# Cross-attention kernel: context and projection weights loaded in turned form

## The diff under test

The host side lays out `ctx_t`, `wq_t`, `wk_t`, `wv_t` and `rhs_t` as turned copies; the untransposed context is loaded too. The kernel drops the on-chip transposes of these (the `ct` side work, `turn_weights`, one of the two `rhs` pieces) and the copies out of PSUM behind them. The fp16 parts of the context are made from `cT32` in SBUF. Where a schedule would have an odd number of uses, a `none` entry without TensorE work fills the bank's count. The loads are reordered, with waits between them, and the prologue's order on all engines changes.

```diff
-CT = [(0, 0, "ct", 0), (0, 1, "ct", 1), (1, 0, "ct", 2)]
+CT_AT = {(0, 0): 0, (0, 1): 1, (1, 0): 2}
-FIRST = in_order(RHS, CT, G, M_LATE, MAXES, MROW)
-ODD = in_order(UT, CT, MAXES, MROW)
-EVEN = in_order(OUT, UT, CT, MAXES, MROW)
+FIRST = in_order(RHS, G, M_LATE, MAXES, MROW, FIRST_UP)
+ODD = in_order(UT, MAXES, MROW, ODD_UP)
+EVEN = in_order(OUT, UT, MAXES, MROW, EVEN_UP)
...
             sp.dma_start(x_in[:, 0], x_dram[:, 0]).then_inc(x_loaded, 16)
+            sp.dma_start(wkT[:, :, :], wk_t).then_inc(wk_loaded, 16)
+            sp.dma_start(cT32[:, 0], ctx_t[0]).then_inc(cT_loaded[0], 16)
+            sp.wait_ge(wk_loaded, 16)
             sp.dma_start(x_in[:, 1:NP], x_dram[:, 1:NP]).then_inc(x_rest_loaded, 16)
+            sp.wait_ge(cT_loaded[0], 16)
             sp.dma_start(c32[:, 0], c_dram[0]).then_inc(c_loaded[0], 16)
-            sp.dma_start(wv[:, :], w_v).then_inc(wv_loaded, 16)
+            sp.wait_ge(wvT_zeroed, 1)
...
+                sp.dma_start(wvT[part, odd::2, :], wv_odd[odd]).then_inc(wv_loaded, 16)
+            sp.dma_start(wo[:, :, :], w_out.rearrange("(b p) n -> p b n", p=128)).then_inc(wo_loaded, 16)
...
+            sp.dma_start(cT32[:, 1], ctx_t[1]).then_inc(cT_loaded[1], 16)
             sp.dma_start(c32[:, 1], c_dram[1]).then_inc(c_loaded[1], 16)
...
-                sp.wait_ge(ct_full, NC * (b - 1))
+                sp.wait_ge(ct_lo_done, NC * (b - 1))
+                sp.dma_start(cT32[:, b % 2], ctx_t[b]).then_inc(cT_loaded[b % 2], 16)
...
# TensorE, prologue
-            pe.wait_ge(const_ready, 1)
             pe.wait_ge(wq_loaded, 16)
-            for half in range(2):
-                for i in range(4):
-                    mm = turn_weights(wq, pc[:, half], D, 4 * half + i, i)
-                mm.then_inc(w_full, 1)
             pe.wait_ge(wk_loaded, 16)
...
+            for h in range(HG):
+                product_g(h)
+            pe.wait_ge(const_ready, 1)
             turn_x(0).then_inc(xnT_full, 1)
-            for k in (0, 1):
-                transpose_c(pro, k, k)
...
-            for h in range(H):
+            for h in range(HG, H):
                 product_g(h)
-                if h == HG - 1:
-                    transpose_c(pro, 2, 2)
...
# ScalarE
+            act.dma_start(wqT[:, :, :], wq_t).then_inc(wq_loaded, 16)
+            def ct_hi(s, c):
+                n2, cols = (s.t0 + 1) % 2, slice(c * CW, (c + 1) * CW)
+                if c == 0:
+                    at_least(act, cT_loaded[n2], s.times(8, 24 if not n2 else 16))
+                act.activation(cT_hi[0:DC, n2, cols], cT32[:, n2, cols], ACT.Copy).then_inc(ct_hi_done, 1)
# VectorE
+            def ct_lo(s, c):
...
                 dve.wait_ge(ct_hi_done, s.times(NC, NC + c + 1))
-                dve.tensor_tensor(cT_lo[:, n2, cols], side[0:DC, k % 2, 0:CW], cT_hi[0:DC, n2, cols],
-                                  ALU.subtract).then_inc(side_free[k % 2], 1)
+                dve.tensor_tensor(cT_lo[:, n2, cols], cT32[:, n2, cols], cT_hi[0:DC, n2, cols],
+                                  ALU.subtract).then_inc(ct_lo_done, 1)
...
+            def use_up(s, k, m):
+                dve.memset(unused[:, m:m + 1], 0.0).then_inc(side_free[k % 2], 1)
...
# VectorE, prologue, behind ln_apply(0)
-            dve.wait_ge(x_rest_loaded, 16)
-            ln_moments([1, 2, 3], 3)
-            copy_weights(2, wqT[:, 4:8, :], pc[:, 1], D)
-            copy_weights(4, wkT[:, 4:8, :], pc[:, 3], DC)
             pro = Prologue()
             low_xnT(1, scores[:, 0], slice(0, PAIR))
+            low_g(0)
+            low_g(1)
+            low_g(2)
+            low_g(3)
+            dve.wait_ge(x_rest_loaded, 16)
+            ln_moments([1, 2, 3], 3)
+            ct_lo(pro, 0)
+            g_lo_half(pro, 0, 0)
             dve.wait_ge(ln_rstd, 2)
             for p in range(1, NP):
                 ln_apply(p)
...
+            ct_lo(pro, 1)
+            ct_lo(pro, 2)
```

More of the change, by code:

```diff
@@ L78 @@
 UT = [(4, 0, "ut", 0), (5, 0, "ut", 1)]
-RHS = [(4, 0, "rhs", 0), (6, 0, "rhs", 1)]
+RHS = [(6, 0, "rhs", 0)]
+RHS_AT = (4, 0)
 OUT = [(5, 1, "out", 0), (6, 0, "out", 1), (11, 0, "ft", 0), (11, 2, "fm", 0)]
@@ L84 @@
 MROW = [(9, 0, "mrow", 0), (11, 1, "mrow", 1)]
+ODD_UP = [(11, 1, "none", 0)]
+EVEN_UP = [(11, 0, "none", 0)]
+FIRST_UP = [(11, 0, "none", 0), (11, 0, "none", 1)]
 MROW_AFTER = [3 * NC + 2, NR * NC - 1]
@@ L101, in prepare @@
 def prepare():
-    yield from (("ct", 0), ("ct", 1), ("ct", 2), ("g", 0), ("g", 1))
+    yield from (("g", 0), ("g", 1))
     for m in range(NR * NC):
@@ L201, in at, with build @@
     return [(k, what, m) for k, (what, m, jj, a) in enumerate(schedule) if (jj, a) == (j, place)]
-def build(nc, x, ctx_kv, w_q, w_k, w_v, w_out, b_out, rhs, out):
+def build(nc, x, ctx_kv, ctx_t, wq_t, wk_t, wv_t, w_out, b_out, rhs_t, out):
     with ExitStack() as stack:
@@ L236, in build @@
         bias = sb("bias", [PAIR, D], F32)
-        rhs_in = sb("rhs_in", [D, D], F32)
+        rhsT = sb("rhsT", [D, D], F32)
         rhsT_q = sb("rhsT_q", [D, D], F32)
@@ L262, in build @@
         c32 = sb("c32", [KP, 2, NT, DC], F32)
+        cT32 = sb("cT32", [DC, 2, KV], F32)
         cn = sb("cn", [KP, 2, NT, CN + 1], F16)
@@ L284, in build @@
         row_sc = sb("row_sc", [PAIR, 3], F32)
+        unused = sb("unused", [128, 2], F32)
         q_a = sb("q_a", [PAIR, D], F32)
@@ L300, in build @@
         c_loaded = [sem("c_loaded_even"), sem("c_loaded_odd")]
+        cT_loaded = [sem("cT_loaded_even"), sem("cT_loaded_odd")]
         out_stored = sem("out_stored")
@@ L317, in build @@
         pc_done = sem("pc_done")
-        ct_full, g_full = sem("ct_full"), sem("g_full")
+        g_full = sem("g_full")
         grest_full, grest_copied, grest_lo_done = sem("grest_full"), sem("grest_copied"), sem("grest_lo_done")
@@ L330, in build @@
         exp_done = sem("exp_done")
-        ct_hi_done, g_hi_done = sem("ct_hi_done"), sem("g_hi_done")
+        ct_hi_done, ct_lo_done, g_hi_done = sem("ct_hi_done"), sem("ct_lo_done"), sem("g_hi_done")
         c_hi_done = sem("c_hi_done")
@@ L379, in _ @@
             sp.dma_start(x_in[:, 0], x_dram[:, 0]).then_inc(x_loaded, 16)
+            sp.dma_start(wkT[:, :, :], wk_t).then_inc(wk_loaded, 16)
+            sp.dma_start(cT32[:, 0], ctx_t[0]).then_inc(cT_loaded[0], 16)
+            sp.wait_ge(wk_loaded, 16)
             sp.dma_start(x_in[:, 1:NP], x_dram[:, 1:NP]).then_inc(x_rest_loaded, 16)
+            sp.wait_ge(cT_loaded[0], 16)
             sp.dma_start(c32[:, 0], c_dram[0]).then_inc(c_loaded[0], 16)
-            sp.dma_start(wv[:, :], w_v).then_inc(wv_loaded, 16)
+            sp.wait_ge(wvT_zeroed, 1)
+            wv_odd = wv_t.rearrange("(b two) p c -> two p b c", two=2)
+            for odd in (0, 1):
+                part = slice(DH * odd, DH * odd + DH)
+                sp.dma_start(wvT[part, odd::2, :], wv_odd[odd]).then_inc(wv_loaded, 16)
+            sp.dma_start(wo[:, :, :], w_out.rearrange("(b p) n -> p b n", p=128)).then_inc(wo_loaded, 16)
+            sp.dma_start(bias[:, :], b_out.rearrange("(a n) -> a n", a=1).to_broadcast([PAIR, D]))\
+                .then_inc(bias_loaded, 16)
+            sp.dma_start(cT32[:, 1], ctx_t[1]).then_inc(cT_loaded[1], 16)
             sp.dma_start(c32[:, 1], c_dram[1]).then_inc(c_loaded[1], 16)
-            sp.dma_start(rhs_in[:, :], rhs).then_inc(rhs_loaded, 16)
+            sp.dma_start(rhsT[:, :], rhs_t).then_inc(rhs_loaded, 16)
             for b in range(2, B):
-                sp.wait_ge(ct_full, NC * (b - 1))
+                sp.wait_ge(ct_lo_done, NC * (b - 1))
+                sp.dma_start(cT32[:, b % 2], ctx_t[b]).then_inc(cT_loaded[b % 2], 16)
                 sp.wait_ge(c_lo_done, b - 1)
@@ L407, in side_bank @@
                 return side[:, k % 2]
[L409 to L419, removed]
             def make_g(s, k, half):
@@ L515, in rhs_work, with nothing @@
                 bank = side_bank(s, k)
[L516 to L527, removed]
+                pe.wait_ge(rhs_step, 7)
+                pe.transpose(bank[:, 0:D // 2].bitcast(F16), rhsT_i[:, :], ident16[:, :])
+                pe.matmul(bank[0:PAIR, D:2 * D], ones[:, :], rhs_diag[:, :], start=True, stop=True)\
+                    .then_inc(rhs_full, 1)
+            def nothing(s, k, m):
+                pass
+            WORK = {"g": make_g, "m": make_m, "max": first_pass, "mrow": turn_max, "ut": turn_u,
+                    "out": project_out, "ft": turn_q, "fm": linear, "rhs": rhs_work, "none": nothing}
             def side_work(s, j, place):
@@ L545, in second_pass @@
                     pe.wait_ge(side_free[km % 2], s.freed(km % 2) - later)
+                    pe.wait_ge(ct_lo_done, s.times(NC, NC))
                     if s.t0 >= 2:
@@ L597, in step @@
                         p_times_c(s, NT - LAG + j, -1)
-            def turn_weights(w, bank, rows, block, i):
-                return pe.transpose(bank[:, i * rows:(i + 1) * rows], w[:, block * 128:(block + 1) * 128],
```

(138 more changed lines are left out.)

16 lines of the change are left out of this document (1 added, 15 removed).

## The computation

```python
# x (8, 56, 128), ctx (8, 1500, 96); 16 heads of 64; w_q (128, 1024), w_k, w_v (96, 1024), w_out (1024, 128)
x = x + xattn(layernorm(x), ctx)    # softmax(q k^T / 8) v over the 1500 context rows, then @ w_out + b_out
x = x + ffn(layernorm(x), rhs)      # int8: rows of lhs and columns of rhs scaled by absmax/127, rounded, multiplied
```

## The kernel as it stood

| | |
|---|---|
| time, 3 runs | 329.13 us median (326.94 to 332.58) |
| the profiled execution: its span | 329.5 us |
| TensorE matmul, weight load | busy 308.1 us (94%), 240.7 us (73%) |
| VectorE | 242.5 us (74%) |
| ScalarE, GpSimd | 160.2 us (49%), 165.0 us (50%) |
| the chain that ended last | PE 73%, DVE 14%, issue 6%, DMA 4%, ACT 1% |
| moved by DMA | 7.30 MB |

### Its profile

How to read it: one execution, slowest core, us unless ns; L and a number is a source line. 1 busy time by engine, 2 the same in 40 slices (tenths; PEclk the granted TensorE clock), 3 DMA queues, 4 the chain that set the end, 5 groups by cost and what they waited for, 6 DMA issues and landing times.

```text
span 329.5 us, 8049 instructions
## 1 busy us (share of the span) xinstructions
PE 308.1 (94%) x2818; PEld 240.7 (73%) x2818; DVE 242.5 (74%) x457; ACT 160.2 (49%) x319; POOL 165.0 (50%) x172
## 2 busy tenths in 40 slices
PE   7399999699999999999899989999899989999995
PEld 6297687478767777768676877687678776778895
DVE  4456978986788676887887687868985879776464
ACT  2148976245554554346544652456345623456510
POOL 4114467565764576445844593457545745442200
PEclk9757999999999999999999999999999999999999
DMA  7510010100010001000010001000000000000000
GB/s 200 153 55 0 3 66 7 70 2 0 3 54 18 4 2 60 12 2 7 10 60 0 0 8 62 0 7 0 0 0 0 0 0 0 0 8 3 2 0 9
DMA packets 3732, 7.30 MB, mean 22 GB/s; under 512 B 232, under 2 KB 2392, under 8 KB 3712
## 3 DMA queue, kind: packets, MB, share of 16 engines
q1 hardware_dynamic: 2288, 5.53, 5.2%
q10 hardware_dynamic: 1424, 1.50, 1.9%
HBM read 6.80 MB, written 0.23 MB: 21 GB/s over the span
## 4 chain that ended last, share of the span: by engine, by line
PE 73%; DVE 14%; issue 6%; DMA 4%; ACT 1%; POOL 0%; SPq 0%; POOLq 0%; DVEq 0%
PE pc L576 14%; PE scores L551 10%; PE scores L552 9%; PE scores L553 9%; PE side L466 9%; PE pc L578 7%; DVE maxes L859 6%; DVE prob_lo L1019 4%; DMA c<-in_ctx 4%; PE side L417 4%; PE side L474 1%; ACT uT_hi L743 1%; PE side L483 1%; DVE uT_lo L893 1%; PE side L495 1%
## 5 line engine op out<-in xcount | busy, mean ns | idle before, releaser
L1128 POOL TENSOR_TENSOR prob_lo<-prob 125x448 f16<-125x448 f32 x118 | 112.8, 964 | 120.6 <-ACT prob L764 120.5
L764 ACT ACTIVATE prob<-scores 125x448 f32<-125x448 f32 x192 | 102.9, 544 | 91.5 <-PE scores L553 88.8
L859 DVE TENSOR_REDUCE maxes<-side 128x1 f32<-128x500 f32 x168 | 110.7, 673 | 12.7 <-PE side L466 8.1
L576 PE MATMUL pc<-cn,prob 125*128 125x193 f16 x672 | 95.7, 247 | 0.0
L578 PE MATMUL pc<-cn,prob_lo 125*128 125x97 f16 x672 | 91.9, 207 | 0.0
L576 PEld LDWEIGHTS pc<-cn,prob 125*128 125x128 bf16 x672 | 65.5, 98 | 8.1 <-issue 2.0
L578 PEld LDWEIGHTS pc<-cn,prob_lo 125*128 125x128 f16 x672 | 65.7, 98 | 7.4
L551 PE MATMUL scores<-g_lo,cT_hi 97*125 (+1 forms) x192 | 69.2, 361 | 0.1
L466 PE MATMUL side<-cT_hi,g_hi 96*128 96x500 f16 x168 | 63.4, 377 | 5.4 <-DVE maxes L859 5.1
L552 PE MATMUL scores<-g_hi,cT_lo 96*125 (+1 forms) x192 | 67.8, 353 | 0.0
L553 PE MATMUL scores<-g_hi,cT_hi 96*125 (+1 forms) x192 | 67.2, 350 | 0.0
(11 more groups left out here) (129 smaller groups left out, 335.5 us busy)
## 6 DMA issues: line engine op xcount, KB each, us to landing
c<-in_ctx SPq DMA_DIRECT2D x8, 562.5 KB
wq<-in_L_xattn_w_q ACTq DMA_DIRECT2D x1, 512.0 KB, 4.6
wo<-in_L_xattn_w_out ACTq DMA_DIRECT2D x1, 512.0 KB, 18.8
wk<-in_L_xattn_w_k ACTq DMA_DIRECT2D x1, 384.0 KB, 6.2
wv<-in_L_xattn_w_v SPq DMA_DIRECT2D x1, 384.0 KB, 13.0
out_y<-y SPq DMA_DIRECT2D x4, 56.0 KB, 1.6
x_in<-in_x SPq DMA_DIRECT2D x1, 168.0 KB, 6.6
rhs_in<-in_L_ffn_rhs SPq DMA_DIRECT2D x1, 64.0 KB, 17.6
```

The source lines that it names most:

```text
L576: pe.matmul(acc, prob_hi[:, j % NPB, rows], cn[:, b2, j, 0:CN], start=(j == 0 and r < 4), stop=False, skip_group_check=True)
L764: act.activation(prob[:, j % NPB, half * HALF:(half + 1) * HALF], scores[0:KP, half, 0:HALF], ACT.Exp).then_inc(exp_done, 1)
L859: dve.tensor_reduce(maxes[:, m // NC, m % NC:m % NC + 1], side[:, k % 2, 0:CW], AX.X, ALU.max).then_inc(side_free[k % 2], 1)
L1128: pool.tensor_tensor(prob_lo[:, j % NPB, cols], prob[:, j % NPB, cols], prob_hi[:, j % NPB, cols], ALU.subtract).then_inc(lo_pool, 1)
```

## A guess before measuring

The prediction took a load and the work queued behind it to bound the first 27 us, then TensorE (32.18 us busy of 33 in one loop step); 329.1 - 8 - 9 + 1 = 313 us, range 306 to 321.

## Measured

Faster: a run takes 3.0% less time than it did.

| | before | after |
|---|---|---|
| median | 330.86 us (4 runs, 326.94 to 333.6) | 318.24 us (4 runs, 315.86 to 319.41) |
| ratio | | 0.9703, 95% interval 0.9616 to 0.9789: faster |
| the profiled execution | span 329.5 us | 315.86 us, span 314.0 us |
| VectorE, ScalarE, GpSimd busy | 242.5, 160.2, 165.0 us | 244.4, 155.9, 167.7 us |
| moved by DMA | 7.30 MB | 11.89 MB |

The medians are 12.6 us apart. The ratio amounts to some 10 us, because it is taken against the two shorter of the four runs before (326.94 and 329.13 us); over all its runs here the kernel before repeats near 326.6 us and again at 330 to 334 us, and its profile is of one of those longer runs.

A forecast was written before the change was run, and what follows sets the result against it.

The forecast's parts named there:

- 8 us from the prologue: Prologue: weight products no longer wait for the context or weight transposes; first row-maximum product at about 18.5 us, not 26.72.
- 9 us from the context transposes in seven steps: Steps: 12 context transposes leave TensorE, three runs of 0.43 us on the chain, 1.3 us a step.
- 1 us given back by the rhs quantisation: Quantisation of rhs, now read from SBUF: may cost 1 us once.
- the loads in by 8 to 9 us: Prologue: x, both weights and turned context, about 1.5 MB, estimated at 200 GB/s to be in by then.
- the first row-maximum product at 18.5 us: Prologue: remaining order kept, transposes gone, new serial vector-queue steps giving some back; first maximum at about 18.5 us.
- 1.9 us of context transposes: Prologue, 15.91 to 26.72 us: about 1.9 us of context transposes said to fall away, beside 1.5 us of value-weight transposes.
- VectorE would not refill the gap: Loop steps: the removed transposes stand in the stretch without maxima, so VectorE should not take back the 1.3 us.
- strongest counter-case: Steps: three SBUF-only low-part subtractions growing from 0.68 to 1.85 us delay accumulator release, 3.5 us a step, ending at 337 us.

## Review

### Why the prediction was only partly right

The prediction said 313 us (306 to 321) from 329.1: 8 us from the prologue, 9 us from the context transposes in seven steps, 1 us given back by the rhs quantisation. Measured: 330.86 to 318.24 us in the medians, 12.6 us, and a ratio of 0.9703 (0.9616 to 0.9789), some 10 us. Faster as forecast, by less than forecast. The two profiled runs differ by 15.5 us, close to the 16 of the sum, but there two errors cancel, which is luck: the prologue gave 10.4 us where 8 were counted, and the steps gave 5.1 where 9 less 1 were counted.

The main cause of the gain between the two profiled runs is the prologue. Without the context's load and the transposes ahead of them the weight products start at 5.68 us, and the last row maxima of batch 0 end at 31.72 us and not at 42.10: 10.4 of the 15.5 us. The loop gives 6.0 us more (34.81 to 33.80 us a step, six steps), and step 0 takes 0.9 us back. Over all traces here the prologue ends at 41.57 to 42.33 us in the kernel before and at 31.72 to 33.86 us in the changed one and its variants. Against the runs of the kernel before near 326.6 us the medians are only some 8 us apart; as the loop step is 34.80 to 34.81 us in every trace of that kernel, an estimate would give the loop the larger part there, but no trace is of such a run.

**The prologue: right in size, its cause mostly missed.** The prediction counted removed transposes and the load that no longer stands ahead: the loads in by 8 to 9 us, then what is left of the old order, and the first row-maximum product at 18.5 us. The turned key weights were in at 5.55 us, and the first maximum ran at 15.40 us. From the start of the weight products to it the forecast had some 10 us and the trace 9.7, but with other contents. The forecast took out 1.9 us of context transposes where the stretch it started from, 15.91 to 26.72 us, held only 1.0 us of them (8 of the 12 stood ahead of it). And it did not price the granted clock, at which the same products took 1.96 us before (clock 0.50) and 1.11 us after (clock 1.00):

```profile
18.87 1.96 PE pc L615 x16
```

```profile
7.17 1.11 PE pc L614 x16
```

In the kernel before, TensorE sat idle 5.6 us for the context and then worked at clock 0.50 from 14 to 27 us. With 27 filler products in that idle time, and nothing else changed, the kernel before ends its prologue at 35.67 us at full clock: 5.9 to 6.7 us less can be had there without loading anything in turned form. That the change had all its gain from the clock is not shown; its own prologue still has half clock (0.57 between 14 and 20 us), and ends 4 us earlier than the filler's.

```profile
14.00:20.00 6.00, 5.97 (x35) 3.91 (x34) 3.60 (x7) 2.76 (x8) 0.00 (x0) 0.57 0.89 199
```

Between 8 and 14 us, without and with the filler: in the unchanged kernel (third trace) TensorE was busy 0.59 us of 6, and the next 13 us went at 0.50; with the filler it was busy 5.70 us of 6, and they went at 1.00. What wait is short enough is not shown: with the order alone changed, TensorE was busy 4.43 us of the same 6, and the clock was 0.50 from 10.9 us on.

**The loop: the failed step.** The prediction took the context transposes for 1.3 us a step on TensorE's chain, in seven steps 9 us, and held that VectorE would not refill the gap. Measured were 1.0 us in each of six steps, 6.0 us in all, and step 0 got 0.9 us longer. And VectorE did refill the gap. TensorE is 1.27 us ahead at the first maximum product of a step, but VectorE takes the accumulators as late as before (7.96 against 8.03 us after the `neg_max`) and the result is turned only 0.1 us earlier (12.59 against 12.68 us into the step). The reason is the one that the prediction named as its strongest counter-case, in a smaller size: the low part of the context, now with both inputs in SBUF, took 0.67 us where GpSimd's `prob_lo` ran beside it for under 0.1 us, and 1.40 us where it did for 1.1 us. Out of PSUM it had taken 0.67 to 0.68 us, also with 0.7 us of `prob_lo` beside it. The three of a loop step take 3.1 to 3.7 us in place of 2.0, so 1.0 to 1.6 us more, where the counter-case had 3.5. With nearly all of the low part left out, the accumulators are taken 1.19 us earlier. One line for each kernel (duration in ns, least, median, most):

```profile
L841 DVE TENSOR_TENSOR cT_lo<-side,cT_hi x24: 665/675/676, 15.7 to 255.6; 96x500 f16<-96x500 f32 x24
```

```profile
L806 DVE TENSOR_TENSOR cT_lo<-cT,cT_hi x24: 665/1007/1402, 10.7 to 239.8; 96x500 f16<-96x500 f32 x24
```

VectorE's `prob_lo` varies likewise in the kernel before: 0.61 us with nothing of GpSimd's beside it (at 61.21 us), 1.95 us with 1.5 us of the split and 0.5 us of GpSimd's own `prob_lo` beside it (at 161.20). Not every such meeting costs: at 48.19 us it took 0.61 us with 0.5 us of GpSimd's `prob_lo` beside it.

What saved the loop was in no part of the prediction: TensorE's lead brings GpSimd's 2.30 us split of the context 1.27 us forward, and the `prob_lo` behind the turned result falls out from under it (0.77 us, not 1.95). Two runs show it. With the split alone held back to its old place the step went up by 1.25 us, to 35.05, and the kernel took 325.54 us. With nearly all of the low part left out, the result was turned 1.18 us earlier, `prob_lo` ran into the split again (1.95 us), and the step fell by 0.27 us only (316.76 us). The transposes are still where it begins: put back on TensorE, unread, they return the step to 34.80 us (323.39 us), with the split at its old place and `prob_lo` at 1.94 us.

**Step 0 and rhs: the cost was seen, the lost gain was not.** Seven steps were counted as if all gained 1.3 us. Step 0 went from 34.26 to 35.17 us. Quantising rhs from SBUF, forecast at 1 us, costs some 0.64 us of that (undone, step 0 takes 34.53 us; one pair of traces). The clock also falls to 0.50 behind TensorE's wait there, with the rhs part undone too; it did so as well in one of the three traces of the kernel before, where step 0 was 35.36 us instead of 34.26.

**The base.** The sum was worked out on a trace of 329.5 us span, 4.4 us above the runs near 326.6 us (span 325.1). That those differ in the prologue's clock fits their mean clock (0.989, against 0.973 at a span of 329.0 and 1.0 with the filler at 323.1), but no trace is of one, so it stays open. The profiled run of the changed kernel, on the other hand, is its shortest: with the split held back and with the low part left out, two kernels of the same prologue, the turned key weights landed 0.7 and 1.0 us later, and the last maxima came at 33.5 and 33.9 us rather than 31.72.

### What to carry to other kernels

Before counting the work that a change removes from a prologue, read the granted clock there: what TensorE did behind the wait on a load cost nearly twice here (1.96 us at clock 0.50 against 1.11 at 1.00 for the same products), and a few filler products are a cheap way to find out how much of the loss is clock (27 of them here: the prologue's end at 35.67 us and not at 41.57 to 42.33). When an operand moves from PSUM to SBUF, look at what GpSimd runs beside the instruction: here the same subtraction took 0.67 us from PSUM and up to 1.40 us from SBUF, and a `prob_lo` of 0.77 or 1.95 us, by how much of GpSimd's split ran beside it, decided the step even while TensorE showed 97% busy. A gain that comes by such a meeting is fragile (here moving the split by 1.5 us cost 1.25 us a step): check it by moving the other party alone.

### What the runs showed of the hardware

- One GpSimd instruction that starts 1.5 us later, in the same place of its engine's order, cost 1.25 us a step (33.80 to 35.05): `prob_lo` on VectorE took 2.22 us with 1.7 us of it beside it, and 0.77 us with 0.3 us of it.
- GpSimd's side got longer too: two of its `prob_lo` in a row took 1.85 us in a step before the change (at 150.91 us) and 2.26 us beside two low parts from SBUF (at 139.02), which took 2.33 us together.
- TensorE's clock also fell in step 0 of the changed kernel, some 30 us after it had risen, when TensorE had been busy for 0.44 us of 4 (0.98, then 0.50 in the next 3 us), with 3 us of work at half speed behind it. TensorE's wait there was 3.60 us. In the kernel before, with a wait of 2.71 to 2.72 us in step 0, the clock fell to 0.50 in one of three traces (60.6 to 63.9 us) and stayed at 1.00 in the two others and, with the same 2.72 us, in that with the filler; with the order alone changed it fell (0.50 from 55.3 to 62 us). What decides it is not shown.
